# Two transformer layers on one core: modulation rows by way of DRAM, causal masks of the row maxima on TensorE

### Which function is being tuned?

```python
sa, ca, ga, sb, cb, gb = mod[:, 0], ..., mod[:, 5]
ga = (2 * (ga >= 0) - 1) * jnp.maximum(jnp.abs(ga), 0.25)   # gb the same
h = _layernorm(x) * (1 + ca) + sa
x = x + ga * attn(h)
h = _layernorm(x) * (1 + cb) + sb
x = x + gb * ffn(h)
```

### Which lines change?

There are two parts. First, the modulation rows. The prologue computes them for all samples and both layers with two matmuls of 512 columns (samples on the partitions), ScalarE copies them out, VectorE forms all gates and adds 1 to the scales at the end of c0's start (`mod_gates`), and SP stores them into `mod_dram`. From there SP loads each sample's rows, spread over 128 partitions, into the ring when its slot is free, and `gates_all` in one load for each layer. The PREP step `mod` is gone on all engines, so `slots` places the other steps anew. For the statistics VectorE now copies eps where it made `c_bcast`.

Second, the maxima's masks. For each head of c0 and c1 one bf16 matmul of 384 columns (`max_masks`) puts the masks into the bank of `ps_max` and the scores accumulate onto it; VectorE takes one plain maximum of three blocks of 128, and after a sample's last head one small operation joins the two blocks of the second query half. The exponent's masks, three matmuls of 128 columns in c0 and two in c1, become one of 384. In c1 the window's block holds zeros, written at the start of the stage.

```diff
-        self.mod = mod
-        self.parts = (1, 3, 4)[index]
-        self.gates = ((0,), (2,), (0, 3))[index]
+        self.parts = ((0, 1), (1, 3), (0, 3))[index]
...
-        masks = sb("masks", [P, 2, P], BF16)
+        masks = sb("masks", [P, 2, 3, P], BF16)
...
+        mod_rows = ht_all[0:NB, 0:8 * D].rearrange("b (l k d) -> b l k d", l=2, k=4)
+        gate_rows = ht_all[0:NB, 8 * D:16 * D].rearrange("b (t l k d) -> b t l k d", t=2, l=2, k=2)
...
+        mod_dram = nc.dram_tensor("mod_dram", [2, NB, 4, D], F32, kind="Internal").ap()
...
-            return (["stat", "mod", "xhat"] + (["sq", "hn"] if c.index == 1 else []) + ["ht", "combine", "q", "ot"]
+            return (["stat", "xhat"] + (["sq", "hn"] if c.index == 1 else []) + ["ht", "combine", "q", "ot"]
...
+            act.wait_ge(pro_pe, 4)
+            nc.scalar.copy(mod_rows.rearrange("b l k d -> b l (k d)"), ps_four[0:NB, 0:2, :]
+                           ).then_inc(mod_rows_out, 1)
...
+            for layer in range(2):
+                last = nc.tensor.matmul(ps_four[0:NB, layer, :], silu_c[:, layer, :], wmod[:, layer, 2 * D:],
+                                        start=True, stop=True)
+            last.then_inc(pro_pe, 1)
...
+            def load_gates(layer):
+                sp.wait_ge(select_ready, layer + 2)
+                sp.dma_start(gates_all[:], mod_dram[layer, :, 3, :].partition_broadcast(P)).then_inc(gates_load, 16)
+
+            def load_mod(c, b, r):
+
+                n = n_of(c, b)
+                if c.index == 1 and not isinstance(b, int):
+                    sp.wait_ge(h_done, b - RING + 1)
+                elif c.index == 2 and not isinstance(b, int):
+                    sp.wait_ge(rt_h, b - RING + 1)
+                elif c.index < 2 and not (c.index == 0 and isinstance(b, int)):
+                    sp.wait_ge(y_out, n - RING + 1)
+                lo, hi = c.parts
+                sp.dma_start(mod[:, r, 0:hi - lo, :],
+                             mod_dram[c.layer, bass.ds(b, 1), lo:hi, :].rearrange("o k d -> (o k) d").partition_broadcast(P)
+                             ).then_inc(mod_load[r], 16)
+
+            def load_later_mods(c):
+                with sp.Fori(0, NB // RING - 1) as g:
+                    for r in range(RING):
+                        load_mod(c, g * RING + (RING + r), r)
+
+            sp.wait_ge(mod_rows_dve, 3)
+            sp.dma_start(mod_dram.rearrange("l b k d -> b l k d"), mod_rows).then_inc(mod_store, 16)
+            sp.wait_ge(mod_store, 16)
+            for r in range(RING):
+                load_mod(CFGS[0], r, r)
+            load_select(1)
+            load_later_mods(CFGS[0])
+            for r in range(RING):
+                load_mod(CFGS[1], r, r)
+            load_gates(0)
+            load_later_mods(CFGS[1])
+            sp.wait_ge(moe_done, NB // 2)
+            load_select(2)
+            for r in range(RING):
+                load_mod(CFGS[2], r, r)
+            load_gates(1)
+            load_later_mods(CFGS[2])
...
+            for side, square in enumerate((1, 3)):
+                nc.gpsimd.tensor_copy(masks[:, side, 0:2, :], squares[:, square:square + 2, :])
+                nc.gpsimd.tensor_copy(masks[:, side, 2, :], squares[:, square, :])
...
-                if name == "mod" and c.index > 0:
-
-                    pool.wait_ge(mod_out, n + 1)
-                    scale = mod[:, r, c.index, :]
-                    nc.gpsimd.tensor_tensor(scale, scale, one[:].to_broadcast([P, D]), ALU.add).then_inc(mod_scale, 1)
...
-                if name == "mod":
-                    act.wait_ge(mod_mm, n + 1)
-
-                    at_least(act, y_out, n - RING + 1)
-                    if c.index == 2:
-                        at_least(act, rt_h, b - RING + 1)
-                    nc.scalar.copy(mod[:, r, 0:c.parts, :].rearrange("p a d -> p (a d)"),
-                                   work[bank_of(c, name)][:, 0:c.parts * D]).then_inc(mod_out, 1)
...
-                if name == "mod":
-
-                    dve.wait_ge(mod_out, n + 1)
-                    for g, part in enumerate(c.gates):
-                        gate = mod[:, r, part, :]
-                        nc.vector.tensor_scalar(gate_tmp[:, g, 0, :], gate, 0.0, 0.5, ALU.is_ge, ALU.subtract)
-                        last = nc.vector.scalar_tensor_tensor(gate_tmp[:, g, 1, :], gate, -1.0, gate, ALU.mult, ALU.max)
-                    last.then_inc(gate_a, 1)
-                    dve.wait_ge(gate_a, n + 1)
-                    for g, part in enumerate(c.gates):
-                        last = nc.vector.tensor_scalar(gate_tmp[:, g, 1, :], gate_tmp[:, g, 1, :], 0.25, 2.0,
-                                                       ALU.max, ALU.mult)
-                    last.then_inc(gate_b, 1)
-                    dve.wait_ge(gate_b, n + 1)
-                    if c.index > 0 and isinstance(b, int) and b == 0:
-
-                        dve.wait_ge(select_ready, c.index + 1)
-                    for g, part in enumerate(c.gates):
-                        dst = block_of(gates_all, b) if part >= 2 else mod[:, r, part, :]
-                        last = nc.vector.tensor_tensor(dst, gate_tmp[:, g, 0, :], gate_tmp[:, g, 1, :], ALU.mult)
-                    last.then_inc(gate_done, 1)
...
-                        dve.wait_ge(mod_scale, n - NB + 1)
+                        dve.wait_ge(mod_load[r], 4 * (n - r) + 16)
...
-                if c.causal:
-
-
-                    nc.vector.tensor_copy(wait_cell[:, i % 4:i % 4 + 1], one[:])
                 if i == 0:
                     at_least(dve, mt_mm, n - 1)
-                    if c.causal and not isinstance(n, int):
-                        nc.vector.tensor_copy(wait_cell[:, 4 + r2:5 + r2], one[:])
-                if c.causal:
-                    for k, (first, last) in enumerate(((0, P), (P, 3 * P))):
-                        ins = nc.vector.tensor_tensor_reduce(
-                            ps_max[:, i % 2, first:last], ps_max[:, i % 2, first:last],
-                            q_masks[:].rearrange("p n m -> p (n m)")[:, first:last], 1.0, LEAST, ALU.add, ALU.max,
-                            row_max[:, r2, k, h:h + 1])
-                    ins.then_inc(max_done, 1)
-                else:
-                    src = ps_max[:, i % 2, 0:c.q_cols()].rearrange("p (k s) -> p k s", k=BLK)
-                    nc.vector.tensor_reduce(row_max[:, r2, :, h], src, AX_X, ALU.max).then_inc(max_done, 1)
+                blocks = 3 if c.causal else 2
+                src = ps_max[:, i % 2, 0:c.q_cols()].rearrange("p (k s) -> p k s", k=blocks)
+                nc.vector.tensor_reduce(row_max[:, r2, 0:blocks, h], src, AX_X, ALU.max).then_inc(max_done, 1)
+                if c.causal and i == c.heads - 1:
+                    dve.wait_ge(max_done, hn + 1)
+                    nc.vector.tensor_tensor(row_max[:, r2, 1, 0:c.heads], row_max[:, r2, 1, 0:c.heads],
+                                            row_max[:, r2, 2, 0:c.heads], ALU.max).then_inc(row_max_done, 1)
...
+            def mod_gates():
+
+                gates = [mod_rows[:, layer, 0::3, :] for layer in range(2)]
+                dve.wait_ge(mod_rows_out, 1)
+                nc.vector.tensor_scalar(mod_rows[:, :, 2, :], mod_rows[:, :, 2, :], 1.0, None, ALU.add)
+                for layer in range(2):
+                    nc.vector.tensor_scalar(gate_rows[:, 0, layer], gates[layer], 0.0, 0.5, ALU.is_ge, ALU.subtract)
+                    last = nc.vector.scalar_tensor_tensor(gate_rows[:, 1, layer], gates[layer], -1.0, gates[layer],
+                                                          ALU.mult, ALU.max)
+                last.then_inc(mod_rows_dve, 1)
...
-                    nc.vector.memset(q_masks[:, 1, :], 0.0).then_inc(window_open, 1)
-                    dve.wait_ge(window_open, 1)
+                    nc.vector.memset(masks[:, :, 1, :], 0.0).then_inc(window_open, 1)
...
+                if c.index == 0:
+                    mod_gates()
...
-                if name == "mod":
-
-                    pe.wait_ge(c_bcast_done, n + 1)
-                    nc.tensor.matmul(bank[:, 0:c.parts * D], c_bcast[:, r2, :],
-                                     wmod[:, c.layer, c.mod:c.mod + c.parts * D],
-                                     start=True, stop=True).then_inc(mod_mm, 1)
...
+            def max_masks(c, i):
+                if c.causal:
+                    nc.tensor.matmul(ps_max[:, i % 2, 0:3 * P], ident_bf[:], masks[:, 0].rearrange("p n m -> p (n m)"),
+                                     start=True, stop=False, skip_group_check=True)
...
-                                       k_st[rows, r, g, keys], start=True, stop=True)
+                                       k_st[rows, r, g, keys], start=not c.causal, stop=True,
+                                       skip_group_check=True)
...
-                    nc.tensor.matmul(bank[:, 0:P], ident_bf[:], masks[:, 0, :], start=True, stop=False,
```

(17 more changed lines are left out.)

64 lines of the change are left out of this document (32 added, 32 removed).

### What did one profiled run look like?

One profiled execution on the slowest core, in us unless ns is written; L12 is line 12 of the kernel. 1 busy time (PEld: TensorE's weight loads), 2 busy tenths in 40 slices (PEclk: granted clock), 3 DMA queues, 4 the chain that ended last, 5 costly groups with the idle time before them and its releaser, 6 DMA issues.

```text
span 2439.4 us, 35232 instructions
## 1 busy us (share of the span) xinstructions
PE 2040.3 (84%) x11152; PEld 1325.0 (54%) x11152; DVE 1150.1 (47%) x4250; ACT 738.2 (30%) x1580; POOL 404.9 (17%) x643
## 2 busy tenths in 40 slices
PE   5888888968999999899997999968888888898390
PEld 3555555535555555555556888844554555454160
DVE  3454444345344434443426888845544445544202
ACT  1232333213332232233332222213434243434130
POOL 1111111022111211121100000021222122111505
PEclk9887787656555555555557999966878588858595
DMA  6000000000000000000000000010000000000132
GB/s 206 1 1 1 0 0 1 1 0 1 1 1 2 1 1 2 1 1 1 1 1 1 1 0 0 1 35 1 1 1 0 0 0 0 0 1 1 46 105 73
DMA packets 26201, 30.08 MB, mean 12 GB/s; under 512 B 3745, under 2 KB 19393, under 8 KB 25665
## 3 DMA queue, kind: packets, MB, share of 16 engines
q1 hardware_dynamic: 24000, 24.08, 3.1%
q0 software_dynamic: 2048, 4.20, 0.6%
HBM read 19.88 MB, written 8.39 MB: 12 GB/s over the span
## 4 chain that ended last, share of the span: by engine, by line
PE 75%; DVE 11%; POOL 5%; issue 5%; ACT 3%; DMA 1%; SPq 0%; DVEq 0%; POOLq 0%; ACTq 0%
PE ps_out L1834 15%; PE ps_max L1767 8%; PE ps_work L1725 5%; PE ps_four L1803 5%; PE ps_four L1007 5%; PE ps_max L1018 5%; PE ps_four L1681 4%; PE ps_work L1706 3%; PE ps_four L1706 3%; PE ps_four L1686 3%; PE ps_work L1665 2%; PE ps_four L1789 2%; DVE row_max L1595 1%; PE ps_max L1074 1%; DVE ps_max L1588 1%
## 5 line engine op out<-in xcount | busy, mean ns | idle before, releaser
L1401 ACT ACTIVATE attn_f<-ps_four 128x384 f32<-128x384 f32 (+1 forms) x640 | 339.1, 531 | 464.0 <-PE ps_four L1803 463.1
L1834 PE MATMUL ps_out<-attn_f,v_all 128*9 128x256 f32 (+3 forms) x2560 | 418.7, 468 | 0.6 <-ACT attn_f L1391 0.3
L1767 PE MATMUL ps_max<-k_st,q_st 24*128 24x256 f32 (+3 forms) x1280 | 333.9, 417 | 86.4 <-DVE row_max L1595 73.2
L1803 PE MATMUL ps_four<-q_st,k_st 26*128 26x256 f32 (+3 forms) x1280 | 388.2, 392 | 0.0
L1767 PEld LDWEIGHTS ps_max<-k_st,q_st 24*128 24x128 f32 (+1 forms) x1280 | 210.0, 254 | 213.2 <-issue 93.8
L1803 PEld LDWEIGHTS ps_four<-q_st,k_st 26*128 26x128 f32 (+1 forms) x1280 | 262.8, 252 | 31.2 <-issue 21.0
L1588 DVE CUSTOM_DVE_ANT_0 ps_max<-ps_max,q_masks 128x128 f32<-128x128 f32 (+1 forms) x768 | 256.1, 377 | 0.0
L1834 PEld LDWEIGHTS ps_out<-attn_f,v_all 128*9 128x9 f32 (+1 forms) x2560 | 118.4, 108 | 202.6 <-issue 151.6
L1595 DVE TENSOR_REDUCE row_max<-ps_max 128x2 f32<-128x512 f32 x256 | 168.7, 684 | 80.4 <-PE ps_max L1767 79.4
L1789 PE MATMUL ps_four<-masks,ident_bf 128*128 128x128 bf16 x384 | 106.6, 278 | 76.7 <-DVE row_max L1588 59.9
L1725 PEld LDWEIGHTS ps_work<-strips,attn_f 128*128 128x128 f32 x640 | 137.9, 324 | 16.4 <-issue 16.2
(11 more groups left out here) (243 smaller groups left out, 3069.5 us busy)
## 6 DMA issues: line engine op xcount, KB each, us to landing
wd<-in_L_ffn_W SPq DMA_DIRECT2D x16, 256.0 KB, 2.7
gates_all<-in_select SPq DMA_DIRECT2D x3, 1024.0 KB, 7.3
x_all<-in_L_attn_x SPq DMA_DIRECT2D x8, 256.0 KB, 6.9
slots_dram<-attn_f SPq DMA_DIRECT2D x8, 256.0 KB, 5.5
h_tok<-slots_dram SPq DMA_DIRECT2D x8, 256.0 KB, 2.8
y_dram<-o_both SPq DMA_DIRECT2D x8, 256.0 KB, 2.5
out_x<-x_all SPq DMA_DIRECT2D x16, 128.0 KB
wgu<-in_L_ffn_Wg SPq DMA_DIRECT2D x1, 1024.0 KB, 5.9
```

Source lines behind the costliest of these rows:

```text
L1401: nc.scalar.activation(probs[:, h % 4, 0:w], ps_exp[:, h % 3, 0:w], ACT.Exp, scale=c.scale).then_inc(exp_done, 1)
L1767: ins = nc.tensor.matmul(bank[:, at:at + keys.stop], q_st[rows, r, g, k * P:(k + 1) * P], k_st[rows, r, g, keys], start=True, stop=True)
L1803: ins = nc.tensor.matmul(bank[:, k * S:(k + 1) * S - first], k_st[rows, r, g, k * P:(k + 1) * P], q_st[rows, r, g, first:S], start=not c.c ...
L1834: last = nc.tensor.matmul(ps_out[base:base + c.hd + 1, at + first:at + S], v_tok[c.index][:, r, kb, h // (c.heads // c.kv), :], probs[:, h ...
```

### How long did it take before?

| | before |
|---|---|
| median of 3 runs | 2430.91 us (2418.29 to 2470.23) |
| the profiled execution's own time | 2441.24 us |
| its span | 2439.4 us |
| mean granted TensorE clock | 0.713 |
| TensorE, VectorE, ScalarE, GpSimdE busy | 84%, 47%, 30%, 17% |
| DMA | 30.08 MB |
| c0, c1, c2 in the span | 60 to 488, 550 to 1280, 1660 to 2260 us |

### What happened to the run time?

Faster: a run takes 14.4% less time than it did.

The changed kernel takes 2072.91 us (median of 4 runs, 2063.7 to 2080.95), the kernel before 2424.6; the ratio is 0.8561 with an interval of 0.8507 to 0.8615. I had said 2235 with a range of 2140 to 2420: faster, as forecast, but by 352 us where I had 196 (from 2430.91, the median known when I said it). The profiled execution took 2063.7 us, its span 2061.9.

The account below looks back on a forecast made before the run. TensorE was taken as the bound, by its work, its waits and its clock. c0 -7, c1 +53 and c2 -64 gave 2423 from 2441.2 us; clock gains of 182 gave 2241, stated as 2235 (range 2140 to 2420).

Parts of the forecast that it names:

- I give both a rise of 0.04: c0 and c2: granted clock rises 0.04 as stalls go, 3% of 957 us, -30 us.
- the stall of xhat: c0: transposes wait 1.62 us while xhat stands behind the modulation step; its removal saves 26 us.
- I take it as the likeliest that c1 comes to where its neighbours are, near 0.76: c1: clock rises from 0.54, bounded by 0.54 and 0.90; 783 us become 631, -152 us.
- rival (a): c1's clock stays; total 2413 us on the median's scale, a gain under 1%; chance 0.21.
- rival (d): More than forecast: c1's clock at 0.90, the others near 0.87; 2123 us of the median; chance 0.11.
- VectorE's maximum: c0 and c1: one maximum takes about 0.52 us; a third of the remaining waits, 5 and 6 us, saved.
- the sum's split: c2: -64 us before any clock rise, 24 for the modulation matmul and 40 for the stall behind it.
- its second stall: c2: a like-sized stall per sample at the routing statistics, hanging on GpSimdE's residual sum; left unchanged.
- the matmul and its stalls: c1: modulation matmul gone saves 23 us, the stalls behind it 27.
- The modulation rows through DRAM: Loads and stage starts: taken together as 0 us, between -6 and +12.
- Rival (b): Slower: the stall only changes its name, VectorE meeting xhat before rstd is ready; 2516 us of the median; chance 0.08.
- the masks cost c0 31 us: c0: 8 heads of 384 mask columns on TensorE, 1.9 us a sample, cost 31 us.

Follow-up runs that it names:

- rows alone: The changed kernel with masks and maxima as before, modulation rows through DRAM; 2196.61 us, ratio 0.8984.
- full-height columns: The kernel with only the modulation rows changed, plus 384 useless matmul columns a head over all 128 rows in c0 and c1; 2109.76 us.
- The stall put back: The kernel with only the modulation rows changed, plus five useless VectorE additions ahead of each xhat in c0; 2267.46 us, ratio 0.9312.
- the step moved late: The kernel before with the modulation step of c0 and c2 moved behind the output transposes; 2425.45 us, ratio 0.9902.
- the two fills: The kernel with only the modulation rows changed, plus 384 useless columns a head: over 128 rows 2109.76 us, over 24 or 48 rows 2311.17.
- its fill: The changed kernel plus 384 useless columns over 128 rows ahead of each head's scores in c2; 2047.98 us, ratio 0.8344.
- xhat first: The kernel before with xhat ahead of the modulation step in c0 and c2; 2351.18 us, ratio 0.9569; again for a second profile, 2352.43.
- rows_fill_low: The kernel with only the modulation rows changed, plus 384 useless columns a head over 48 rows in c0, 24 in c1; 2311.17 us.

### Why was the prediction wrong?

From 2441.2 us I took 200 off on the profiled execution, and 377.5 came off (352 by the medians: the profiled execution of the kernel before lies 17 us above its median, that of the changed kernel 9 below). By stages, forecast and measured: c0 -20 and -103, c1 -99 and -180, c2 -81 and -80, the rest 0 and -15. The runs split the two stages that were off:

| | c0 | c1 |
|---|---|---|
| before | 422 | 729 |
| rows alone | 331 (-91) | 672 (-57) |
| and full-height columns | 344 (+13) | 573 (-99) |
| and VectorE's single maximum, the exponent's masks in one: the changed kernel | 319 (-25) | 549 (-24) |

Each figure is from one profile. With the same code c1 took 655 to 684 us with the rows alone and 549 to 557 with the changed kernel.

**The step that failed first** is "I give both a rise of 0.04" for c0. The stall went nearly as I had summed it, 0.4 us of 1.6 a sample being left, but the clock rose by 0.21. I had treated the clock as a matter of c1 and had costed a stall at its own length. The stall put back costs over twice that, and the stall removed from the old kernel gives just its length: what a wait does to the clock depends on what stands around it. Of c0's 91 us the runs show 23 to 30 for the stall of xhat, and 48 for the step moved late, in which those are contained. Where the other 43 come from stays open, between the step's work and the places and banks of the steps behind it. TensorE's two waits behind k and v (L1707 for ScalarE, L1697 for VectorE), 10.8 us of 270 with the step moved late and not among the waits with the rows alone, may be a part: 15 us of the stage at their own length. That is argued, not shown:

```profile
PE ps_four L1707 <- ACT k_st L1333: 5.6, 12, 0.5
PE ps_work L1697 <- DVE split L1509: 5.2, 11, 0.5
```

**The second** is "I take it as the likeliest that c1 comes to where its neighbours are, near 0.76". The cause is the one that I had supposed and not claimed, full-height columns, as the two fills show, and rival (a) fell; the size was off, 0.87. By the slope of rival (d) c1 would be 783/1.36 = 576 us at 0.87, 55 less than the 631 of the forecast. The neighbours were a poor measure: c0 sat at 0.76 with stalls of its own, and c2 for want of full-height columns, as its fill shows. Neither told where a stage with three times the masks comes to.

**VectorE's maximum** is the third term. Its 0.555 us lie within my bounds and near the 0.52, but the sum gave it 11 us in c0 and c1, a third of the waits and nothing by way of the clock. The last row of the table has 49 for it together with the exponent's masks in one; 21 of them are shorter waits for maxima, and how much of the rest is the maximum's no run shows. By the Trainium skill, VectorE: DVE Perf Modes, section Rules for kernel authors, which expects only the plain speed of a `tensor_reduce` on a hot path, not even the 11 would have come. The trace speaks against that: a reduction of 384 elements takes 0.555 us, where the sequence that it replaces began every 0.66 us.

**What held.** c2 to 1 us, in part by luck: with xhat first and all of the step's work still in place c2 already gave 45 and 66 of the 80 us, so the sum's split, 24 for the matmul and 40 for the stall, is not borne out. I had also left its second stall, which shrank with the first (0.74 us, where one as long as the first had stood); that the steps stand elsewhere is the likely reason. The waits for maxima became shorter and not fewer, 33 in 420 us for 32 in 550. The masks' 0.17 us at the upper level, half of the 0.32 that I had taken for the lower. In c1 the matmul and its stalls were worth 57 us (45 to 74 with the other profiles of that code) for the 50 of the sum. The modulation rows through DRAM: c0's scores start 1 us earlier, and the gap before c1 is 3 us shorter; the gap before c2 is 12 us shorter, some 8 of them in c2's start, which is more than the 6 that I had allowed. Rival (d), at 2123, was the nearest and still too slow. Rival (b) did not come: the waits for xhat in c2, 11.6 us of 420, and for hn in c1, 8.7 of 470 for 8.1 of 630 before, are small. That the masks cost c0 31 us was a sum of columns at the old clock; as time the same columns cost 13.

### What carries over to other kernels?

Where a stage moves between the two clocks, a change on TensorE is not costed in columns or waits alone: put useless full-height matmuls into the stage first, and see whether it gets shorter, as c2 did (532 to 500 us). The low matmuls tried here (24 and 48 rows of 128) left the clock within 0.04 of where it was or lowered it (0.92 to 0.77 in c0), so work that is moved to TensorE is best moved as full-height work where there is a choice. A stall's price is to be read with the clock of the stretch behind it, and a neighbour's clock is no forecast while the neighbour has stalls of its own.

### What did the runs show of the hardware?

A stage gets faster by work that nobody needs: c2 from 532 to 500 us with 240 bf16 matmuls of 384 columns over 128 rows. The same columns over 24 rows added 3 to 12 us (541 and 532 being the bounds of c2 without them) where 240 x 0.16 = 38 would be their length in a row, so most of their length was hidden; where, the runs don't show.

What makes the clock fall in c0 is open. In the kernel before, TensorE waits 0.46 us for k_st and then twice at the start of a sample, and the last wait ends just as the clock falls (the windows are the 6 us in which these waits end and the 7 us behind them):

```profile
283.22 0.73 PE L1706 MATMUL ps_four<-split,select 64*128 64x256 f32 x4 [0.46 <-ACT k_st L1332]
...
287.01 0.23 PE L1789 MATMUL ps_four<-masks,ident_bf 128*128 128x128 bf16 x1 [0.78 <-DVE q_st L1609]
...
288.73 0.23 PE L1789 MATMUL ps_four<-masks,ident_bf 128*128 128x128 bf16 x1 [0.72 <-DVE row_max L1588]
```

```profile
283.00:289.00 6.00, 4.27 (x34) 2.79 (x34) 2.98 (x13) 2.42 (x6) 0.00 (x0) 1.00 0.00 0
289.00:296.00 7.00, 5.38 (x30) 3.69 (x29) 3.84 (x23) 1.92 (x5) 0.90 (x2) 0.50 0.00 0
```

With the rows alone the last two waits are the same, and the clock stays:

```profile
287.96 0.23 PE L1813 MATMUL ps_four<-masks,ident_bf 128*128 128x128 bf16 x1 [0.78 <-DVE q_st L1619]
...
289.68 0.23 PE L1813 MATMUL ps_four<-masks,ident_bf 128*128 128x128 bf16 x1 [0.72 <-DVE row_max L1598]
```

```profile
284.00:297.00 13.00, 10.63 (x83) 7.14 (x81) 8.46 (x44) 4.87 (x12) 1.64 (x3) 1.00 0.00 0
```

So those two waits alone do not decide. The wait for k_st is not among the waits with the rows alone; whether it counts, no run shows. It is not needed for a fall: with the low columns (`rows_fill_low`) c0 has no such wait among its waits, and its mean clock is 0.77.
